# A fused attention and ternary feed-forward layer on one core: the residual loaded in 16 tiles, a new order in the passage between the two halves, and the next query's cast moved amid the exponentials

**Trace summary.** How to read it: one execution, slowest core, us unless ns; L and a number is a source line. 1 busy time by engine, 2 the same in 40 slices (tenths; PEclk the granted TensorE clock), 3 DMA queues, 4 the chain that set the end, 5 groups by cost and what they waited for, 6 DMA issues and landing times.

```text
span 1076.3 us, 15066 instructions
## 1 busy us (share of the span) xinstructions
PE 1047.0 (97%) x5014; PEld 884.8 (82%) x5014; DVE 759.4 (71%) x2109; ACT 476.2 (44%) x1114; POOL 369.0 (34%) x264
## 2 busy tenths in 40 slices
PE   8999999899999999999999999979999999999997
PEld 7887888788888888888888888768887888788885
DVE  6676767688888888888888898745465355455656
ACT  6465555456555555555555465522422222222220
POOL 4254234334343434244335354431152033123101
PEclk9999999999999999999999999989999999999999
DMA  7887676756666665765574455401021011011022
GB/s 254 258 282 229 197 232 174 227 181 187 195 192 187 176 200 182 198 199 168 156 209 149 145 159 152 137 20 40 1 79 40 1 59 41 19 39 40 10 79 79
DMA packets 95614, 149.90 MB, mean 139 GB/s; under 512 B 9008, under 2 KB 60208, under 8 KB 95536
## 3 DMA queue, kind: packets, MB, share of 16 engines
q1 hardware_dynamic: 88624, 136.35, 41.9%
q10 hardware_dynamic: 6912, 12.59, 4.0%
HBM read 94.37 MB, written 54.53 MB: 138 GB/s over the span
## 4 chain that ended last, share of the span: by engine, by line
PE 84%; DVE 6%; DMA 5%; ACT 2%; issue 2%; POOL 1%; SPq 1%; POOLq 0%; DVEq 0%
PE ps L1236 63%; PE ps L1454 10%; PE ps L1272 10%; DMA aside<-turned 2%; DMA v_aside<-stage 1%; PE ps L1374 1%; ACT probs L798 1%; DVE stats L931 1%; DMA vals<-v_aside 1%; DVE turned L1038 1%; DVE probs L1060 1%; DMA probs<-in_w_v 1%; DVE probs L1027 1%; DVE qt_lo L884 0%; POOL raw L611 0%
## 5 line engine op out<-in xcount | busy, mean ns | idle before, releaser
L585 POOL TENSOR_TENSOR pt_lo<-pt_lo,pt_hi 128x512 fp32r<-128x512 f32 (+1 forms) x128 | 200.1, 1585 | 295.9 <-ACT pt_hi L741 295.0
L798 ACT ACTIVATE probs<-probs,negmax 128x128 f32<-128x128 f32 (+3 forms) x256 | 141.0, 552 | 170.1 <-DVE negmax L1065 170.1
L611 POOL TENSOR_SCALAR raw<-fraw,nthr 128x512 f32<-128x512 f32 x48 | 85.1, 1778 | 196.0 <-DVE wk_hi L964 80.0
L1236 PE MATMUL ps<-xt_hi,wa_hi 128*128 128x512 f32 x384 | 149.8, 390 | 0.8 <-DVE wa_lo L964 0.8
L1236 PE MATMUL ps<-xt_hi,wa_lo 128*128 128x512 f32 x384 | 150.2, 391 | 0.0
L1236 PE MATMUL ps<-xt_lo,wa_hi 128*128 128x512 f32 x384 | 150.0, 391 | 0.0
L1038 DVE STREAM_TRANSPOSE turned<-probs 128x256 f32<-128x256 f32 (+1 forms) x384 | 137.2, 383 | 13.1 <-DMA aside<-turned 10.8
L1272 PE MATMUL ps<-pt_hi,vals 128*128 128x512 f32 (+3 forms) x512 | 124.1, 315 | 2.7 <-DMA vals<-v_aside 2.7
L1236 PE MATMUL ps<-wd_hi,mid_hi 128*128 128x512 f32 x256 | 102.2, 399 | 5.7 <-DVE resid_late L912 5.7
L1060 DVE CUSTOM_DVE_ANT_0 probs<-ps,mask 128x256 f32<-128x256 f32 (+2 forms) x192 | 102.8, 551 | 2.7 <-PE ps L1236 0.9
L781 ACT ACTIVATE probs<-ps,scales 128x512 f32<-128x512 f32 x64 | 44.1, 689 | 135.8 <-PE ps L1236 135.7
(11 more groups left out here) (141 smaller groups left out, 2171.0 us busy)
## 6 DMA issues: line engine op xcount, KB each, us to landing
aside<-turned SPq DMA_DIRECT2D x64, 640.0 KB, 3.0
pt_lo<-aside SPq DMA_DIRECT2D x256, 160.0 KB, 3.2
v_aside<-stage SPq DMA_DIRECT2D x16, 512.0 KB, 5.4
vals<-v_aside SPq DMA_DIRECT2D x64, 128.0 KB, 3.6
resid<-in_x_t SPq DMA_DIRECT2D x16, 256.0 KB, 5.7
raw<-in_w_q SPq DMA_DIRECT2D x16, 256.0 KB, 4.7
fraw<-in_w_up ACTq DMA_DIRECT2D x16, 256.0 KB, 3.6
raw<-in_w_dense SPq DMA_DIRECT2D x16, 256.0 KB, 4.4
```

The costliest lines, as they stand in the source:

```text
L585: nc.gpsimd.tensor_tensor(to, to.bitcast(F32), in_quarters(pt_hi[:, :], lo, hi).bitcast(F32), ALU.subtract).then_inc(pt_split, 1)
L611: nc.gpsimd.tensor_scalar(below[m % len(below)], fraw[:, m % FRAW, :], nthr[:, which:which + 1], None, ALU.is_lt).then_inc(below_done, 1)
L798: nc.scalar.activation(t, t, ACT.Exp, bias=negmax[:, n % 2, i:i + 1], scale=SCALE, accum_out=rowsum[:, n % 2, i:i + 1]).then_inc(exp_done, 1)
L1236: last = mm(bank_ap, w, v, start=n == 0, stop=n == len(terms) - 1)
```

**Starting point.**

| what | before |
|---|---|
| median of three runs | 1079.2 us |
| the profiled execution's own time | 1078.1 us |
| its span in the profile | 1076.3 us |
| TensorE matmul busy | 1047.0 us (97%) |
| VectorE busy | 759.4 us (71%) |
| ScalarE busy | 476.2 us (44%) |
| GpSimd busy | 369.0 us (34%) |

**Reference program.**

```python
q = einsum('bsh,he->bse', x, w_q).reshape(b, sq, GROUPS, HPG, KVC)     # w_q scaled by 6.013
k, v = split(einsum('bsh,he->bse', x, w_kv), 2)
scores = einsum('bqgpd,bkgd->bgqpk', q, k) * KVC ** -0.5                # causal
ctx = einsum('bgqpk,bkgd->bqgpd', softmax(scores), v)
x = layernorm(x + einsum('bse,eh->bsh', ctx, w_dense))
wu, wg, wd = (clip(round(w / mean|w|), -1, 1) * mean|w| for w in (W_up, W_gate, W_down))
x = layernorm(x + (silu(x @ wu.T) * (x @ wg.T)) @ wd.T)
```

**Patch.** Three things change. The residual is loaded in 16 transfers of 256 KB, each with a semaphore of its own, over heads 4 to 19, and each after the head's own trip to `aside`. In the passage, ternary pieces 4 and 5 are made at the end of the last head and pieces 6 and 7 where 4 and 5 were; ScalarE casts the last probabilities ahead of the first hidden tile, and normalises batch 2 after the casts of the transposed rows instead of before them; TensorE transposes two tiles of batch 1 before the last `pv`. In every head ScalarE casts the next query after the exponential of tile 1 and not after all four, and VectorE takes its low part before it waits for `turn_sent`.

```diff
-        end_tern = {13: 2, 14: 3}
-        below_slots = {9: 0, 10: 1, 12: 2, 13: 3}
+        end_tern = {13: (2,), 14: (3,), 15: (4, 5)}
+        below_slots = {9: 0, 10: 1, 12: 2, 13: 3, 14: 4, 15: 5}
...
-            resid_loads = {5: 0, 9: 1, 13: 2, 14: 3}
+            resid_loads = {4 + t: ((0, t),) for t in range(QT)} | {8 + t: ((1, t),) for t in range(QT)}
+            resid_loads |= {13: ((2, 0), (2, 1)), 14: ((2, 2),), 15: ((2, 3),)}
+            resid_loads |= {16 + t: ((3, t),) for t in range(QT)}
...
-                    if n in resid_loads:
-                        if g < 1:
-                            b = resid_loads[n]
-                            if b < 2:
-                                sp.wait_ge(x_split_pool, (b + 1) * KT)
-                            else:
-                                sp.wait_ge(turn_ready, turn_of["v", B - 1, QT - 1] + 1)
-                            sp.dma_start(resid_of(b), x_nat[b]).then_inc(resid_loaded[b], 16)
+                    if g > G - 2:
+                        for m in tern_loads.get(n, ()):
+                            sp.wait_ge(tern_done, m - FRAW + 1)
+                            load_ffn(m, m)
                     turn(head, head // 2, n % 2)
...
+                    for b, t in resid_loads.get(head, ()):
+                        if b < 2:
+                            sp.wait_ge(x_split_pool, (b + 2) * KT)
+                        else:
+                            sp.wait_ge(turn_ready, turn_of["v", B - 1, QT - 1] + 1)
+                        sp.dma_start(resid_of(b)[:, t, :], x_nat[b][:, t, :]).then_inc(resid_loaded[b][t], 16)
...
-                    if g > G - 2:
-                        for m in tern_loads.get(n, ()):
-                            sp.wait_ge(tern_done, m - FRAW + 1)
-                            load_ffn(m, m)
...  (GpSimd)
-            batch_one_over_std(1)
-            for m in (4, 5):
-                compare_below(m % 2, 0, m, m)
-            pt_low(G * N - 1, 1)
             for m in (6, 7):
                 compare_below(m % 2, 0, m, m)
+            batch_one_over_std(1)
+            pt_low(G * N - 1, 1)
             batch_one_over_std(2)
...  (ScalarE)
-                    if n < N - 1:
-                        next_q(g, n)
-                    else:
-                        if g < G - 1:
-                            next_q(g, n)
+                        if i == 1:
+                            if n < N - 1 or g < G - 1:
+                                next_q(g, n)
...
             ctx_evacuate(G * N - 2, B - 1, HPG - 2)
+            pt_high(G * N // 2 - 1, 1)
             hidden_high(0, 0)
             silu(0, 1)
-            pt_high(G * N // 2 - 1, 1)
             hidden_high(0, 1)
...
             hidden_high(0, 2)
-            normalise(2)
             silu(0, 3)
             for m in (KT + 2, KT + 3):
                 x1_high(m)
             hidden_high(0, 3)
+            normalise(2)
...  (VectorE)
-                dve.wait_ge(resid_loaded[b], 16)
+                dve.wait_ge(resid_loaded[b][t], 16)
...
                     divide(head, par, 1)
+                    if n < N - 1 or g < G - 1:
+                        next_q(g, n)
                     reciprocal(head, par, 2)
                     if head:
                         dve.wait_ge(turn_sent[1 - par], 16 * ((head - 1) // 2 + 1))
...
                     reciprocal(head, par, 3)
-                    if n < N - 1 or g < G - 1:
-                        next_q(g, n)
...
             hidden(0, 0)
-            first_ternary(4)
-            first_ternary(5)
+            first_ternary(6)
+            first_ternary(7)
...
             hidden_low(0, 1)
-            first_ternary(6)
-            first_ternary(7)
...  (TensorE)
             gate(2)
-            pv(G * N - 1, 1)
             pe.wait_ge(turn_freed, START + N_TURNS)
             for m in (KT, KT + 1):
                 x1_transpose(m)
+            pv(G * N - 1, 1)
```

More of the change, by code:

```diff
@@ L236, in layer @@
         x_landed = [[sem(f"x_landed{b}{k}") for k in range(KT)] for b in range(B)]
-        resid_loaded = [sem(f"resid_loaded{b}") for b in range(B)]
+        resid_loaded = [[sem(f"resid_loaded{b}{t}") for t in range(QT)] for b in range(B)]
         turn_sent = [sem(f"turn_sent{p}") for p in range(2)]
@@ L1001, in end_ffn @@
                                             ALU.add).then_inc(tot_done, 1)
-                if n in end_tern:
-                    first_ternary(end_tern[n])
+                for m in end_tern.get(n, ()):
+                    first_ternary(m)
             def hidden(c, u):
```

**Estimate beforehand.** The prediction took TensorE, busy 97% of the span, as the bound, so only its idle and half-clock time could be won. It summed 8.5 + 3.5 - 1 - 0.5 = 10.5 us saved: 1068.7 us, between 1064 and 1073.5.

**Effect.** New time over old: 0.9825, so faster.

The change took the kernel from 1079.77 us to 1060.65 us (medians of four runs each; 1060.13 to 1061.49 after). The ratio is 0.9825, 95% interval [0.9808, 0.9842], so 17.1 to 20.7 us are saved; 10.5 us were forecast. The profiled execution took 1061.49 us with a span of 1059.7 us. The two spans differ by 16.6 us and the medians by 19.1, because the profiled execution of before (1078.1 us) was 1.7 us faster than its median and that of after 0.8 us slower.

What follows compares the result with a forecast made beforehand.

Steps and rivals of the forecast that it cites:

- The wait of the third output tile goes, with the half clock behind it: Passage, last batch: moving batch 2's normalise last removes TensorE's 5.7 us wait and 2.85 us lost to clock, about 8.5 us.
- The rest of the passage's order gives nothing: Passage: the 1.9 us ternary-piece wait and 1.7 us of clock beside it go, but nothing is counted for them.
- The 1 us charged for it: Passage: the last weighted sum waits longer for the last probabilities' low part, behind two comparisons and a later 1/std on GpSimd.
- The end of the first group of heads returns 3.5 us: Two waits at the scores, 5.1 us in all: quarter loads behind the store and the query's earlier low part return 3 to 4.
- The query's low part ahead of the wait helps there: End of the first group: shares the 3 to 4 us return with the quarter loads; gives nothing in the steady heads.
- Tiles that come late cost 0.5 us: Residual tiles loaded only one head before their addition may hold VectorE up, 0.5 us in all.
- The case against the change: Four late residual tiles each stall VectorE, then TensorE, 3 us; passage's 8.5 us moves to last weighted sum; near 1083 us.

**Why the prediction had the direction right and the size wrong.**

The forecast was 1068.7 us, between 1064 and 1073.5. The kernel took 1060.65 us, with 19.1 us saved instead of 10.5: faster than the fast end of the range. The main cause of the gain is that the residual's 1 MB loads no longer stand ahead of the round trip of the probabilities through DRAM: with the 16 smaller transfers behind that trip alone the kernel took 1069.24 us, 10.4 us less. The second cause is the normalise of batch 2 behind the casts of the transposed rows: added to those transfers, it alone brought the kernel to 1060.3 us, as fast as the whole change. The step that failed is the size of the first of these: it was put at 3.5 us.

- **The wait of the third output tile goes, with the half clock behind it: 8.5 us, less 1 us.** Right in mechanism and near in size. The 5.7 us wait, in the passage between the two halves, is gone, and the clock there rose from 0.50 to 1.00. The passage became 6.3 us shorter in the trace of the change, where 7.5 us were forecast; with the normalise alone moved it was 7.6 us shorter than with the 16 transfers alone (60.1 to 52.5 us), and the times gave 7.2 us by the ratios, 8.9 by the medians.
- **The rest of the passage's order gives nothing.** Right. The waits of 1.9 and 0.8 us for ternary pieces went, but 4.5 us of others came: 2.0 for the last probabilities' low part, as forecast, 1.7 for the normalised rows of batch 1, 0.8 for a residual tile. Without that reordering the kernel took the same 1060.3 us. The 1 us charged for it doesn't show in the times.
- **The end of the first group of heads returns 3.5 us.** This term failed, and it is most of the miss: the residual's transfers gave 10.4 us (8.6 to 12.2). The term came from two waits at the scores, 5.1 us in all, put down to VectorE's 4.25 us wait for the store of the turned probabilities. One of the two, 1.2 us, was read wrong: it stands at head 4, 17 us before the first residual load is issued, and stays after the change. What the 1 MB loads cost in that trace was 8.8 us by the starts of the heads: 2.6 at head 6, whose weighted sum waited 2.28 us for the fetch of V; 4.6 between the starts of heads 14 and 16, with the 3.86 us wait; and 1.6 at head 16, behind it, at a granted clock of 0.84 and then 0.73. The first was not tied to the residual load issued 16.5 us before it, and the last was not counted, though the same cost was counted in the passage. The rest is that one trace was taken for the size of a loss that varies: in three traces of kernels with the 1 MB loads in the old place, the last head began at 672.0, 674.5 and 678.3 us, in four with the 16 transfers at 662.5 to 665.1 us. The trace of before was the mildest; the means differ by 11.2 us.
- **The query's low part ahead of the wait helps there.** Not shown. Moved alone it kept the waits of 3.56 and 4.11 us, since head 16 also needs the key's low part, which stayed behind; with it left out of the whole change the kernel took the same time (1060.3 us), though the times leave room for 2 or 3 us. Alone it did save 2.9 us (1.4 to 4.5), and no wait in its trace says where; that stays open, and so does why the new order of the passage alone gave 4.1 us in the times where the others point to 7 or more. Both kernels keep the 1 MB loads in their old place, so chance in those waits may be the reason, but it wasn't tested.
- **Tiles that come late cost 0.5 us.** VectorE did wait 4.2 us for two of them in the whole change, and no wait of TensorE came of it, so the charge was not due there. It was near in two of the kernels with the query's cast in its old place: VectorE waited 4.5 and 5.4 us for late tiles, and TensorE 0.56 and 0.54 us behind it. The case against the change, four tiles that each stall TensorE by 3 us and a passage that gains nothing, was put near 1083 us; with the 3.5 us back its terms come to 1087.7. No tile did that.

**What to carry to other kernels.**

When one queue carries both a round trip that the program waits for and bulk loads with time to spare, issue the bulk load behind the round trip; here that alone gave 9.0 us of 1080 (7.2 to 10.8), and cutting it up as well gave 10.4 (8.6 to 12.2), no clear difference. Search the waits for every victim of a suspected transfer, those further down the queue too, and read the granted clock behind each long wait. Before a loss is sized from one trace, compare that execution's own time with the median; here it was 1.7 us below it. On an engine that serves a waiting chain in program order, put the work that nobody waits for last: one moved line gave 7 us.

**What the runs showed that was not expected.**

A store of 640 KB, counted to the issue of the loads back that wait for it, took 3.0 us in most heads and 6.4, 6.7, 7.3 and 9.8 us behind a 1 MB load issued 0.7 to 3.7 us ahead of it. One head after the store of 6.7 us, with no residual load directly ahead, the store still took 3.6 us, and 6.1 and 5.6 us in two other kernels with the 1 MB loads in the old place (the query's move alone, the passage alone). The same waits came out different from trace to trace: 2.28, 3.56 and 4.6 us for the fetch of V in the three kernels that keep those loads, and the first and the last of these run the same program up to there. TensorE's clock did not fall after the 2.28 us wait (1.00 from 85 to 170 us), but it did behind 3.86 us (0.84, then 0.73) and behind 5.7 us (0.50). Nor do equal waits always have the same outcome: in the passage waits of 1.7 us for the normalised rows and 2.0 to 2.6 us for the last probabilities were followed by 0.87 and 0.76 in the trace of the whole change, and by 1.00 in that without the query's move.
